# Moving one VectorE step, the halving of the up-scale row, from before the first layer 1 row maximum to behind the last weight split

**Trace summary.** The page is one execution under the profiler, slowest core; times in us unless marked ns, Lnnn a source line. Parts: engine busy times, 40 slices in busy tenths (PEclk is TensorE's granted clock), DMA queues, the critical chain, the costliest instruction groups (busy, mean ns, idle before and its releaser), DMA issues.

```text
span 196.4 us, 3057 instructions; the slowest of 8 cores (190.6 to 196.4 us)
## 1 busy us (share of the span) xinstructions
PE 179.1 (91%) x1172; PEld 150.7 (77%) x1172; DVE 130.9 (67%) x224; ACT 110.9 (56%) x194; POOL 55.4 (28%) x65
## 2 busy tenths in 40 slices
PE   7889999999999999999999985999999997887870
PEld 7568889788889888999999974999899774343330
DVE  1268776749682967735746606439999378999864
ACT  5275735462484458535575505277399779777530
POOL 2000150430030431310025000114042046878490
PEclk9999999999999999999999998799999999999999
DMA  6989789785210300447755999999700000020025
GB/s 128 258 330 330 205 279 288 264 256 168 72 58 3 107 0 0 157 167 254 214 134 121 154 204 201 259 206 170 229 2 5 0 0 0 2 81 29 0 107 213
DMA packets 12590, 27.76 MB, mean 141 GB/s; under 512 B 1696, under 2 KB 4768, under 8 KB 12576
## 3 DMA queue, kind: packets, MB, share of 16 engines
q1 hardware_dynamic: 9968, 24.43, 39.1%
q0 software_dynamic: 2608, 3.15, 11.8%
HBM read 28.62 MB, written 2.10 MB: 156 GB/s over the span
## 4 chain that ended last, share of the span: by engine, by line
PE 53%; SPq 13%; DMA 12%; DVE 12%; ACT 5%; issue 2%; POOL 1%; DVEq 0%; ACTq 0%
PE kg L656 9%; PE kg L650 9%; PE kg L653 9%; DMA ctxT_raw<-in_s_wup_dram 7%; SPq L339 5%; DMA ctx_raw<-in_ctx_dram 5%; PE double L798 4%; PE single L715 3%; DVE sm L990 3%; SPq L336 2%; DVE kT_room L998 2%; PE double L756 2%; PE single L682 2%; PE double L662 2%; PE double L694 2%
## 5 line engine op out<-in xcount | busy, mean ns | idle before, releaser
L650 PE MATMUL kg<-kT_parts,w_parts 128*128 128x256 f32 x128 | 37.5, 293 | 0.0
L656 PE MATMUL kg<-kT_parts,w_parts 128*128 128x256 f32 x128 | 36.5, 285 | 0.0
L653 PE MATMUL kg<-kT_parts,w_parts 128*128 128x256 f32 x128 | 36.4, 285 | 0.0
L852 DVE TENSOR_TENSOR w_parts<-w_raw,w_parts 128x1024 fp32r<-128x1024 f32 x22 | 26.8, 1220 | 10.1 <-ACT w_parts L488 10.0
L650 PE MATMUL kg<-ctxT_parts,w_parts 128*128 128x512 f32 x64 | 26.7, 417 | 1.3 <-ACT w_parts L466 1.3
L488 ACT ACTIVATE w_parts<-w_raw 128x1024 fp32r<-128x1024 f32 x22 | 23.2, 1054 | 4.7 <-PE kg L656 3.9
L653 PE MATMUL kg<-ctxT_parts,w_parts 128*128 128x512 f32 x64 | 25.2, 394 | 0.2 <-DVE ctxT_parts L858 0.2
L656 PE MATMUL kg<-ctxT_parts,w_parts 128*128 128x512 f32 x64 | 25.2, 394 | 0.0
L650 PEld LDWEIGHTS kg<-kT_parts,w_parts 128*128 128x128 f32 x128 | 24.9, 195 | 0.3
L653 PEld LDWEIGHTS kg<-kT_parts,w_parts 128*128 128x128 f32 x128 | 24.8, 194 | 0.3
L656 PEld LDWEIGHTS kg<-kT_parts,w_parts 128*128 128x128 f32 x128 | 24.7, 193 | 0.0
(11 more groups left out here) (195 smaller groups left out, 375.8 us busy)
## 6 DMA issues: line engine op xcount, KB each, us to landing
w_raw<-in_w_chunks_dram SPq DMA_DIRECT2D x22, 512.0 KB, 6.6
ctxT_raw<-in_ctx_T_dram SPq DMA_DIRECT2D x8, 256.0 KB, 9.3
xs<-in_x_dram SPq DMA_DIRECT2D x4, 512.0 KB, 11.9
ctx_raw<-in_ctx_dram SPq DMA_DIRECT2D x4, 512.0 KB, 8.3
out_dram<-xs SPq DMA_DIRECT2D x8, 256.0 KB, 2.1
w_raw<-in_w_chunks_dram SPq DMA_DIRECT2D x4, 256.0 KB, 7.7
wuT<-in_w_up_T_dram POOLq DMA_DIRECT2D x1, 1024.0 KB, 19.6
wdT<-in_w_down_T_dram POOLq DMA_DIRECT2D x1, 1024.0 KB, 29.0
```

The costliest lines, as they stand in the source:

```text
L650: nc.tensor.matmul(bank, w_hi[:, i % 2, k, :], of_hi, start=(k == 0), stop=False)
L653: nc.tensor.matmul(bank, w_hi[:, i % 2, k, :], of_lo, start=False, stop=False)
L656: ins = nc.tensor.matmul(bank, w_lo[:, i % 2, k, :], of_hi, start=False, stop=(k == KD - 1))
L852: nc.vector.tensor_tensor(w_lo[:, i % 2, :, :].rearrange("p k m -> p (k m)"), w_raw[:, i % RAW, :], w_hi[:, i % 2, :, :].rearrange("p k m ...
```

**Old kernel.**

| what | value |
|---|---|
| device time, median of 3 | 198.3 us (197.55 to 198.75) |
| span of the profiled execution, slowest core (core 1) | 196.4 us |
| spans of the eight cores | 190.6 to 196.4 us |
| busy: TensorE, VectorE, ScalarE | 179.1, 130.9, 110.9 us |
| core 1: VectorE idle before L984, until `s_wup` landed | 5.7 us |
| the same on core 3 (span 190.6 us) | 2.7 us |
| core 1: TensorE idle before L762, until ScalarE's L517 | 3.2 us |
| the same on core 3, two such waits together | 0.5 us |
| issue to landing: `s_wup` row, `s_wdown` row (core 1) | 13.6, 14.9 us |

**Reference program.**

```python
x = x + tanh(g_xattn[0]) * L0_xattn(layernorm(x), ctx)
x = x + tanh(g_ffn[0])   * L0_ffn(layernorm(x), A, B, Wr, br)
x = x + tanh(g_xattn[1]) * L1_xattn(layernorm(x), ctx, Wq, bq, Wk, bk)
x = x + tanh(g_ffn[1])   * L1_ffn(layernorm(x), ...)

# L1_ffn
gate_out = (qg @ w_gate.T) * sg * s_wgate[None, :]
up_out   = (qu @ w_up.T)   * su * s_wup[None, :]
inter    = clip(silu(gate_out) * up_out, -10, 10)
out      = (qi @ w_down.T) * si * s_wdown[None, :]
```

**Patch.** Only VectorE's list in `SCHEDULE` changes. `halve.0` leaves its place between `weights.17` and `scores1.0` and comes behind `weights.23`, in front of `codes.1`. Its body, its waits and its signal stay, and so do the lists of the other engines.

```diff
-weights.17 halve.0 scores1.0 norm3.2 weights.18 turn_probs1.0 lora.3 pv1.0 weights.19 scores1.1 weights.20 norm3.3
-codes.0 turn_probs1.1 weights.21 pv1.1 weights.22 scales.0 weights.23 codes.1 scales.1 scores1.2 turn_probs1.2 gate.0
+weights.17 scores1.0 norm3.2 weights.18 turn_probs1.0 lora.3 pv1.0 weights.19 scores1.1 weights.20 norm3.3
+codes.0 turn_probs1.1 weights.21 pv1.1 weights.22 scales.0 weights.23 halve.0 codes.1 scales.1 scores1.2 turn_probs1.2 gate.0
```

**Outcome.** Faster: a run takes 1.4% less time than it did.

The kernel became faster, from 198.36 to 195.15 us (medians of 20 executions each; ratio 0.9859, 95% interval 0.9831 to 0.9887).

A forecast was written before the change was run, and what follows sets the result against it. TensorE was taken to bound the kernel, starved by VectorE's wait for the up-scale row. Core 1: 196.4 - 2.5 - 1.7 + 0.4 = 192.6 us, plus 0.5 given back and 1.9 to device time: 195.0 us, range 193.0 to 197.3.

The forecast's parts named there:

- TensorE was starved by a wait that nothing needed yet: Core 1, before the first attention block's row maximum: VectorE waits 5.69 us for the up-scale row to halve; TensorE idles 3.17 us.
- The price of the idle TensorE: Core 1, two 3 us windows: of 3.17 us idle, 0.7 kept for maximum, exponential and hand-overs, so 2.5 us go.
- The clock term of 1.7 us: Core 1, after TensorE's idle time: granted clock 0.90 and 0.53 for 3 us each costs 0.30 + 1.41 us, to be regained.
- The price of the step behind the last weight split: Halving at its new place on VectorE: 0.43 us of work, before the third block's maximum, charged up to 0.4 us.
- What would be given back: Chunks 19 and 20, queued behind the up-scale row, wanted about 4 us earlier with DMA share about 1.0: 0.5 us lost.
- The sum for core 1: Core 1's span: 196.4 - 2.5 - 1.7 + 0.4 = 192.6 us, before the 0.5 us given back.
- The two terms that were too cautious: Core 1: 2.5 us regained from TensorE's idle time, and up to 0.4 us charged for the halving behind the last split.
- the one that was too low by 1.4: The 0.5 us given back, through chunks 19 and 20 being wanted about 4 us earlier.
- The 1.9 us from span to device time: Added to core 1's forecast span, with the 0.5 us given back, to reach 195.0 us of device time.
- The rival: Slow transfers stay the limit; chunk 19 to 21's late split holds TensorE 4 us, plus 0.43: 198.7 us; over 0.5% slower: 0.04.

**Why the prediction was right, and where its terms were off.**

The main cause of the gain is the wait of VectorE for the transfer of the up-scale row. It stood in front of the first layer 1 row maximum, on which TensorE depended, and it was 2.4 to 5.7 us long on the eight cores. The first 2.3 us of it cost nothing, because the maximum had to wait that long for its scores anyway; the rest was lost, and on three cores 1.5 to 1.6 us more, through a lower TensorE clock. With the wait alone put back into the changed kernel the time was 197.28 us (ratio 0.9962 to the kernel before); with the work alone put back it was 196.53 us (0.9896); with the row loaded earlier and the step at its old place it was 195.23 us (0.9889), beside 195.15 us (0.9859) for the change itself. The intervals separate the wait alone from the change (0.9914 to 1.0011 against 0.9831 to 0.9887), and the early row from the kernel before (0.9828 to 0.9949). They don't separate the wait alone from the work alone; there the traces do, with 13.9 to 20.1 us from the end of the split of weight chunk 17 to that of chunk 19, against 13.9 us on every core.

- That TensorE was starved by a wait that nothing needed yet was right. VectorE stood 5.7 us before the halving on core 1, and after the change 0 us on every core. What remains is its wait of 2.66 us for the scores.
- The price of the idle TensorE was set too low: 2.5 us of 3.17, with 0.7 kept for the maximum, the exponential and their hand-overs. None had to be kept. After the change TensorE is busy 6.00 us of the same 6, because it has projection matmuls to finish while VectorE and ScalarE do that work, and its first matmul on the probabilities starts without a wait. On core 1 the stretch between the splits of chunks 17 and 19 shortened by 18.75 - 13.85 = 4.9 us, which is the 3.17 us of idle time and the 1.7 us of clock.
- The clock term of 1.7 us was right to about 0.2 us: counted from VectorE's wait (5.69 - 2.33 = 3.36 us), 1.5 of the 4.9 us are left for it, where TensorE's own idle time leaves 1.7. After the idle time the granted clock was 0.90 and 0.53 in two windows of 3 us on core 1, and without it 1.00. In the experiment with the wait alone it fell again, on one core to 0.88, 0.50 and 0.50 in three such windows. The Trainium skill, page "TensorE: Matmul & The Clock Gate", section "What's actually happening", says that the gate passes half the pulses, 1.2 GHz, after the engine has been idle; by that rule the 0.50 is the lower level, and the trace agrees.
- The price of the step behind the last weight split, up to 0.4 us, was too high: nothing reached the end. On VectorE the cost was about 0.4 us, but TensorE had other matmuls to do first: ScalarE's wait for the third block's transposed probabilities shrank from 0.85 us (core 3 before) to 0.50 us (core 0 after), which takes up the delay. The kernel without any halving had the same ratio, 0.9861 against 0.9859.
- What would be given back was estimated at 0.5 us, because chunks 19 and 20 were to be wanted about 4 us earlier. ScalarE waited for neither on any core: on core 1 they had landed at 120.1 and 123.4 us and were split from 123.6 and 124.9. What was lost came at chunk 22, on three cores of eight: 1.9 us on core 1, 0.9 and 0.6 on two others. The reason given doesn't hold for it, as its load is issued when the split of chunk 19 ends and so moved with the work; it took 10.5 us to land on core 1, where it had taken 7.9 before. Nothing shows that the change made it slower: with the wait put back, one core that didn't wait for the row had a load of 10.2 us too, and in the other kernels without the wait this loss was 0 to 0.7 us a core.
- The sum for core 1 was 192.6 us, or 193.1 with the 0.5 given back, and the measured span 192.1. It closes from parts: 196.4, less 1.2 because core 1 came 1.2 us earlier to the stretch in this execution, less 4.9, plus 1.9, less 0.1 behind the split of chunk 23. The two terms that were too cautious (1.1 us together) and the one that was too low by 1.4 nearly cancelled. The 1.9 us from span to device time held (2.0 in the execution of 195.23 us). But the forecast followed core 1 alone, and the device time is that of whichever core ends last, so a good part of the closeness of 195.0 to 195.15 us is luck.
- The rival, in which the wait only moves to chunks 19 to 21 and holds TensorE for the same 4 us, did not come. Of those chunks only 21 was waited for, by 0.5 and 0.7 us on two cores. What was lost, at most 1.9 us, goes with chunk 22 and its slower load.

A gain of 4.9 us on the slowest core became 3.2 us of device time. The time is that of the last of eight cores, and once the wait is gone another one is last: a core whose chunk 22 is late, or one that came late from its first loads, as cores 3 and 7 did by about 5 us in the profiled execution. Which of the two decides more often was not measured.

**What to carry to other kernels.**

On an engine that works strictly in order, a small preparatory step belongs behind everything that needs the engine sooner, and not at the point where its data should have arrived. To price a wait there, subtract the time for which the next step would have waited anyway: here 2.3 us of the 5.7. A wait for a load can differ by core and execution, here by 3 us between cores, and it is paid by whatever comes next on that engine. Compare one fixed stretch across all cores: a stretch of different length on each core points to a load or a shared resource, one of equal length to dependencies. When the wait can't be moved, try to issue the load earlier; here that was worth as much, within the interval of four executions. Before calling a new wait a consequence of the change, look at when its load was issued and how long it took.

**What the runs showed of the hardware.**

- A VectorE `tensor_scalar` of 128x512 f32 that takes 0.43 us alone took 2.39 to 2.40 us on all eight cores when it began inside a GpSimd `tensor_tensor` of 2.71 to 2.96 us, and it ended 0.3 us behind it. A VectorE `tensor_tensor` of 128x1024 took 3.19 us beside that operation and 1.21 us after it. The Trainium skill, page "SBUF — State Buffer", section "Who interferes with whom", says that VectorE and GpSimd share a pair of ports, and that of a two-port `tensor_scalar`, or of an operation with two SBUF inputs, and a reading GpSimd operation the later one waits. By that rule, the trace agrees. It does so in the other direction too: the GpSimd operation itself began inside a VectorE weight split and ended 2.02 to 2.04 us behind the end of that split on all eight cores, whether it lasted 2.71 or 2.96 us.
- So the duration of an instruction in the profile can include such blocking, and its price is read from the instructions around it. Here 2.40 us on the page cost 0.4 us on the engine and nothing at the end.
- The granted clock fell on the three cores of the kernel before whose TensorE was idle 2.0, 2.0 and 3.2 us in this stretch, and stayed at 1.00 on two where it was idle 1.5 and 1.7 us (idle time read from windows of 3 us).
- The same row of 256 KB took 10.3 to 13.6 us from issue to landing when it was issued behind chunk 18 (at 105 us on core 1), and 4.8 to 9.4 us when it was issued directly behind the row before it. In the first case three weight loads of 1 MB each had been issued by GpSimd just before (from 102.9 us on core 1), in the second not yet; whether they are the reason was not tested.
- The load of a 512 KB weight chunk, issued at the same point of the same work, took 6.9 to 10.5 us to land, by core and execution. A load of up to 8.6 us delayed nothing.
